# Softmax of a gated cross-attention block: row maxima subtracted on GpSimd, exponentials in two pieces a turn, row sums on VectorE

## The diff under test

ScalarE no longer takes the maximum as a bias and no longer accumulates row sums. GpSimd adds the negated maxima to all 16 rows in one operation on 128 x 1024; ScalarE then takes the exponentials of 512 columns at a time, two operations a turn; VectorE sums the rows in one reduction of 128 x 1024 ahead of its reciprocal. In GpSimd's program the new operation stands behind the normalisation of the turn before and ahead of the turn's other work. VectorE's next row maxima wait for the subtraction in place of the exponentials.

```diff
--- before.py
+++ after.py
@@ -255,7 +255,9 @@
         s_sc = sem("scores_done")
         s_msk = sem("scores_masked")
         s_max = sem("row_max_ready")
+        s_shift = sem("row_max_subtracted")
         s_exp = sem("exp_done")
+        s_rsum = sem("row_sums_ready")
         s_ri = sem("row_inverse_step")
         s_pn = sem("probs_normalised")
         s_pt = sem("probs_transposed")
@@ -872,10 +874,17 @@
                     pool.wait_ge(s_ri, u + 1)
                     pool.tensor_tensor(by_row(u), by_row(u), rinv[:].unsqueeze(2).to_broadcast([P, HP * NB, S]), ALU.mult).then_inc(s_pn, 1)
 
+                def subtract_max(u):
+
+                    pool.wait_ge(s_max, u + 1)
+                    pool.tensor_tensor(by_row(u), by_row(u), nmax[:].unsqueeze(2).to_broadcast([P, HP * NB, S]), ALU.add).then_inc(s_shift, 1)
+
                 for u in range(Q * G + 1):
                     g, q = u // Q, u % Q
                     if u >= 1:
                         normalise_probs(u - 1)
+                    if u < Q * G:
+                        subtract_max(u)
                     if u == 2:
                         pool.wait_ge(s_nprod, NNB)
                         pool.wait_ge(s_wmxp, 1)
@@ -963,11 +972,7 @@
 
                 def exponentials(u, hp):
 
-                    for batch in range(NB):
-                        i = hp * NB + batch
-                        one = sm[u % 2][:, hp, batch * S:(batch + 1) * S]
-                        e = act.activation(one, one, ACT.Exp, bias=nmax[:, i:i + 1], accum_out=rsum[:, i:i + 1])
-                    return e
+                    return act.activation(sm[u % 2][:, hp], sm[u % 2][:, hp], ACT.Exp)
 
                 def probs_copy(v):
 
@@ -995,7 +1000,7 @@
                     more = u + 1 < Q * G
                     if more:
                         xm_high(u + 1, 0)
-                    act.wait_ge(s_max, u + 1)
+                    act.wait_ge(s_shift, u + 1)
                     exponentials(u, 0)
                     if more:
                         xm_high(u + 1, 1)
@@ -1159,12 +1164,14 @@
                                              op0=ALU.mult, op1=ALU.add).then_inc(s_msk, 1)
                     dve.wait_ge(s_msk, u + 1)
                     if u >= 1:
-                        dve.wait_ge(s_exp, u)
+                        dve.wait_ge(s_shift, u)
                     dve.tensor_reduce(nmax[:], by_row(u), AX_X, ALU.max, negate=True).then_inc(s_max, 1)
 
                 def row_inverse(u):
 
                     dve.wait_ge(s_exp, u + 1)
+                    dve.tensor_reduce(rsum[:], by_row(u), AX_X, ALU.add).then_inc(s_rsum, 1)
+                    dve.wait_ge(s_rsum, u + 1)
                     if u >= 1:
                         dve.wait_ge(s_pn, u)
                     dve.reciprocal(rinv[:], rsum[:]).then_inc(s_ri, 1)
```

## The computation

```python
x = x + jnp.tanh(g_xattn[0]) * xattn(_layernorm(x), ctx_1024, mask, Wq, Wk, Wv, Wo)   # the change acts here
x = x + jnp.tanh(g_ffn[0]) * ffn(_layernorm(x), gate_w, gate_b, expert_bias, w_gate_up, w_down)
...
def xattn(text_hidden, vision_tokens, vision_mask, Wq, Wk, Wv, Wo):
    # 64 sequences of T_text = T_vis = 64; 16 heads of 128, 8 key/value heads
    scores = jnp.einsum('bhtd,bhsd->bhts', q, k) / scale
    scores = jnp.where(mask, scores, -jnp.inf)
    attn = jax.nn.softmax(scores, axis=-1)
    out = jnp.einsum('bhts,bhsd->bhtd', attn, v)
    return out.transpose(0, 2, 1, 3).reshape(B, T_text, N_HEADS * HEAD_DIM) @ Wo
```

## Where the time went without the edit

| what | value |
|---|---|
| time, median of 3 (lowest to highest) | 879.86 us (877.87 to 881.23) |
| the profiled execution | 878.3 us, span 876.4 us |
| TensorE (PE) busy | 796.6 us, 91% |
| VectorE (DVE) busy | 640.6 us, 73% |
| ScalarE (ACT) busy | 464.3 us, 53% |
| GpSimd (POOL) busy | 394.8 us, 45% |
| the exponentials with their sums (L969) | 170.1 + 97.8 us on ScalarE |

### One profiled run, no edit

The page is one execution under the profiler, slowest core; times in us unless marked ns, Lnnn a source line. Parts: engine busy times, 40 slices in busy tenths (PEclk is TensorE's granted clock), DMA queues, the critical chain, the costliest instruction groups (busy, mean ns, idle before and its releaser), DMA issues.

```text
span 876.4 us, 20893 instructions
## 1 busy us (share of the span) xinstructions
PE 796.6 (91%) x7117; PEld 590.3 (67%) x7118; DVE 640.6 (73%) x1356; ACT 464.3 (53%) x1535; POOL 394.8 (45%) x474
## 2 busy tenths in 40 slices
PE   4679799799999999999999997878879999999995
PEld 4356557476777767777677775656657777777774
DVE  4887879878978878978878878855785555555553
ACT  1386457376767767677676774534323333333331
POOL 2012223645544554654654553553474444444444
PEclk9898999899999999999999999899999999999999
DMA  8906511003003012011021020123367444442432
GB/s 269 312 3 213 190 34 31 1 1 102 6 21 89 1 41 68 2 57 51 1 71 37 1 71 10 50 73 50 57 134 139 79 77 69 77 66 52 70 66 25
DMA packets 58787, 60.69 MB, mean 69 GB/s; under 512 B 8913, under 2 KB 52561, under 8 KB 58705
## 3 DMA queue, kind: packets, MB, share of 16 engines
q1 hardware_dynamic: 42976, 42.19, 17.4%
q0 software_dynamic: 14304, 16.87, 11.2%
q10 hardware_dynamic: 1424, 0.55, 0.2%
HBM read 36.28 MB, written 25.13 MB: 70 GB/s over the span
## 4 chain that ended last, share of the span: by engine, by line
PE 71%; DVE 16%; ACT 5%; issue 3%; DMA 2%; POOL 2%; SPq 0%; DVEq 0%; ACTq 0%; POOLq 0%
PE banks L1571 17%; PE banks L1609 15%; PE banks L1706 13%; PE banks L1724 8%; PE banks L1639 5%; PE banks L1591 4%; PE banks L1623 2%; PE banks L1714 2%; DVE big L1176 2%; PE banks L1699 2%; DMA big<-in_wq_t 1%; ACT big L969 1%; DVE big L1148 1%; ACT big L983 1%; DVE stats L1085 1%
## 5 line engine op out<-in xcount | busy, mean ns | idle before, releaser
L914 POOL DMA_INDIRECT out<-big,mn x78 | 121.6, 1559 | 146.5 <-DVE big L1457 130.1
L1609 PE MATMUL banks<-mn,big 128*128 128x256 f16 x1536 | 181.0, 275 | 3.8 <-DVE big L1176 3.8
L1571 PE MATMUL banks<-xt_hi,mn 128*128 128x512 f16 x512 | 162.9, 390 | 21.4 <-DVE big L1176 15.8
L969 ACT ACTIVATE big<-big,nmax 128x64 f32<-128x64 f32 x512 | 170.1, 337 | 15.6 <-DVE nmax L1163 15.6
L1706 PE MATMUL banks<-big,mn 128*128 x936 | 168.0, 316 | 7.3 <-DVE mn L1449 4.0
L1609 PEld LDWEIGHTS banks<-mn,big 128*128 128x128 f16 x1536 | 151.7, 99 | 29.3 <-issue 4.4
L1036 ACT ACTIVATE mn<-banks,t_sc 128x352 f32<-128x352 f32 x78 | 43.3, 555 | 173.4 <-PE banks L1706 173.4
L957 ACT ACTIVATE big<-banks 128x1024 f16<-128x1024 f32 x64 | 64.9, 1014 | 120.1 <-PE banks L1571 120.1
L1706 PEld LDWEIGHTS banks<-big,mn 128*128 128x128 f16 x936 | 90.7, 99 | 46.4 <-issue 10.2
L873 POOL TENSOR_TENSOR big<-big,rinv 128x1024 f32<-128x1024 f32 x32 | 60.9, 1902 | 131.6 <-DVE rinv L1170 131.1
L1453 DVE TENSOR_TENSOR mn<-banks,mn 128x384 f16<-128x384 f32 x78 | 43.5, 557 | 100.2 <-ACT mn L1030 100.0
(11 more groups left out here) (222 smaller groups left out, 1261.9 us busy)
## 6 DMA issues: line engine op xcount, KB each, us to landing
mn<-expert_rows SPq DMA_DIRECT2D x78, 129.0 KB, 2.1
big<-in_w_gu_t SPq DMA_DIRECT2D x8, 704.0 KB, 7.0
out<-x_res SPq DMA_DIRECT2D x8, 512.0 KB, 5.3
x_res<-in_x SPq DMA_DIRECT2D x7, 512.0 KB, 8.5
expert_rows<-big SPq DMA_DIRECT2D x17, 129.0 KB, 3.1
big<-in_wq_t SPq DMA_DIRECT2D x4, 512.0 KB, 12.0
ctx_t_s<-in_ctx_t SPq DMA_DIRECT2D x8, 256.0 KB, 3.0
ctx_s<-in_ctx SPq DMA_DIRECT2D x8, 256.0 KB, 3.4
```

What stands on the lines that cost most here:

```text
L914: pool.indirect_dma_start(out_rows, bass.IndirectOffsetOnAxis(ap=xg[i][:, D + 1:D + 2].bitcast(I32), axis=0), ys[i], None, bounds_check=B ...
L969: e = act.activation(one, one, ACT.Exp, bias=nmax[:, i:i + 1], accum_out=rsum[:, i:i + 1])
L1571: mm = pe.matmul(xo_ps[:, hh, :], w[:, kc, h, :], r[:, kc, :], start=(n == 0), stop=(n == 3 * KC - 1))
L1609: mm = pe.matmul(acc[:, j, :], o[:, hh, j * P:(j + 1) * P], w[:, h, :], start=(h == 0 and n == 0 and j % 2 == 0), stop=(h == H - 1 and n = ...
```

## A guess before measuring

The prediction took TensorE to bound the kernel where the change acts. It summed 8.5 us lost to VectorE's reduction less 2.5 us gained from shorter exponentials to 6 us slower: 886 us, range 879 to 894.

## On the chip

Run time went up by 8.7%.

The changed kernel takes 954.77 us (median; 953.25 to 956.63) against 878.87 us for the kernel before, a ratio of 1.087 (95% interval 1.0825 to 1.0909): 75.9 us slower. The profiled execution has a span of 953.8 us.

A forecast was written before the change was run, and what follows sets the result against it.

The forecast's parts named there:

- GpSimd has room.: On GpSimd, each turn: one added operation like its normalisation, 1.9 us, was taken to fit.
- The row sums on VectorE's chain: VectorE's added reduction ahead of the reciprocal reaches the end in one turn of four: 1.2 us in seven groups, 8.5 us.
- ScalarE's relief worth nothing in the middle: Where TensorE bounds the kernel, about 4.1 us less ScalarE work a turn gains nothing unless ScalarE's end releases TensorE.
- The reading beside it: From 180 to 540 us, TensorE's only listed wait for VectorE is 3.0 us in five pieces.
- A gain of 2.5 us in the early turns and the last: Third turn: 2.65 us of exponentials become 0.6 plus 1.2, gaining 0.8; similar in second and last, about 2.5 in all.
- The strongest way to the other side: VectorE's wait for ScalarE at the chain's head shortens beyond the added reduction, leaving only the early turns' gain: 877 us.

## Afterwards

### Why the prediction was wrong

The prediction had 886 us, in a range of 879 to 894 us, by a sum of 8.5 us lost to the row sums and 2.5 us gained by the exponentials in early turns. The direction was right, the size wrong by more than ten times: the loss is 75.9 us.

**The main cause.** GpSimd's new subtraction has to wait for the row maxima, and the rest of GpSimd's work of the turn stands behind it in program order. So the weight splits, two of about 4.4 us in a turn with q = 3 (the fourth of a group's four turns), began 3.2 us behind the start of that turn's row maximum and no longer 3.7 us ahead of it. There they meet VectorE's operations on the context and the routing, whose inputs all lie in SBUF, and these wait for GpSimd's: four context rows took 5.83 us and not 1.10, the mask's bias 1.58 and not 0.41. In the fourth group the turn with q = 3 went from 15.67 to 22.20 us, and the one with q = 0, where a split meets the routing's small operations, from 14.92 to 16.84. TensorE, which waits for the routing behind them, stood 5.2 us in each of six groups, and ran for some us at a lower granted clock after it (0.65 against 1.00, its 16 head products 3.31 us and not 2.00). With nothing changed in the softmax, only GpSimd's other work put behind the maxima and an idle operation of about 2.2 us ahead of it, the kernel took 928.78 us (one timed execution) beside 876.94: 51.8 us against the change's 75.9. From the other side: with the splits out of the turns in both kernels, the change cost 28.6 us and not 75.9, so that 47 us hang on the splits, and the middle turns with q = 3 cost 0.26 us more and not 6.5, so that it is the splits and not the subtraction itself that hold VectorE there. With the splits left in and put ahead of the subtraction the changed kernel took 919.89 us, and with only the context rows moved to ScalarE (their factor from the mask, one everywhere, left out) 919.92 us in one timed execution.

The Trainium skill, "SBUF — State Buffer", section "Who interferes with whom", says that VectorE and GpSimd share a pair of ports under an exclusive lock, which VectorE takes for a fast-mode `tensor_scalar`, or for two SBUF inputs against a GpSimd operation that reads SBUF, and that `tensor_reduce` never contends. The traces agree in each: the held operations are of these forms and end with GpSimd's, while a reduction keeps its length (the row maximum 1.22 us in the kernel before, also where it runs beside a split), and so do the operations with an input in PSUM (684 ns after, 683 before).

**"GpSimd has room."** The prediction said that GpSimd could take one more operation of 1.9 us a turn, and its sum had no term for what this does to GpSimd's other work. This is the step that failed: that term was put at nothing, and the runs showed 47 to 52 us. The step was read from busy time, 44 of 80 us, and that much was true: the subtraction's 1.9 us a turn fitted. But GpSimd takes its work in program order, and behind the new wait the splits could only come later. The kernel before already held signs of the contact. Its context split (L1106, L1108), beside the last operations of a weight split, took 1.47 and 1.80 us, and with the splits out of the turns 0.48 and 0.75 us. And a `tensor_scalar` of 128 x 2 for the splits' scale (L643), 0.17 us at its shortest, took 1.69 us in each middle group and ended with GpSimd's normalisation (290.91 and 290.89 us).

**The row sums on VectorE's chain: 1.2 us in one turn of four.** Right. The turn with q = 2 went from 17.07 to 18.31 us, TensorE's longest wait there from 0.6 to 1.9 us, while it stayed at 17.13 us with GpSimd's order changed and no row sums on VectorE; with the splits out of the way a whole middle group went from 62.22 to 63.47 us. That is the full price of the change in a steady group, the subtraction's 1.9 us ahead of the exponentials included.

**ScalarE's relief worth nothing in the middle.** Right but for a quarter of a microsecond. ScalarE's busy time fell by 132.9 us, and the turn with q = 1, the only one that got shorter, went from 14.72 to 14.49 us. The reading beside it, that 3.0 us were TensorE's only listed wait for VectorE, left out one of 0.8 us for the routing positions, which changes nothing in the sum. The operations were sized right: 0.63 us for an exponential of 512 columns (0.6 predicted), 1.90 and 1.21 us for the other two.

**A gain of 2.5 us in the early turns and the last, from shorter exponentials on the chain.** Wrong in sign. The first group went from 74.0 to 84.9 us, and with the splits out of the turns in both kernels still from 73.0 to 84.6. Of this 6.2 us are the first turn (18.20 to 24.41): the first subtraction came 7.05 us behind GpSimd's reduction across partitions, a passage that had been hidden, and the row maxima it needs had been ready for 9.8 us. Putting the subtraction ahead of that reduction did not help (956.00 us), since the passage the other way took 5.95 us. In the turn in which the chain ran through the exponentials (u = 3, which the prediction calls the third), the trace before has VectorE waiting only 0.80 us for them, having worked until then on something else; so the shorter exponentials could give 0.8 us and not a chain's length, against 1.21 us more of work. The same turn also had a VectorE operation of 128 x 1 held by the subtraction itself, 1.78 us and not 0.69, and grew from 19.76 to 22.04 us. The last group, too, grew, from 52.08 to 53.86 us.

**The strongest way to the other side** (the chain's wait for ScalarE shortens by more than the reduction adds, 877 us) did not come: at the head of that chain VectorE waited for GpSimd's Newton steps (1.34 us at 287 us) and had no wait for ScalarE to lose.

What stays open: how the loss of the meetings divides between the waiting itself and the lower clock, and how much of the 51.8 us the idle operation's own meetings make. TensorE's idle time grew by 58.7 us and its busy time, for the same instructions, by 18.7 us; no run held the clock while keeping the waits.

### What to carry to other kernels

An operation with a wait, put into an engine's program ahead of other work, moves everything behind it: ask what those operations will then run beside, and look in the trace for forms whose mean length varies, since that is where two engines already get in each other's way. Between VectorE and GpSimd it is the operands that decide: in this kernel GpSimd's work did not lengthen VectorE's reductions or its operations with an input in PSUM, and held its `tensor_scalar` and two-input operations from SBUF to SBUF, each for up to the length of one of GpSimd's. And a train of instructions in a chain is worth only the wait at its end, not its length.

### What the runs showed of the hardware

- While GpSimd ran elementwise operations back to back, VectorE's `tensor_scalar` operations from SBUF to SBUF got through at about one for each of GpSimd's: four of 0.34 us took 5.83 us beside operations of 1.36 to 1.49 us. Small operations are held like large ones: one of 128 x 32 (0.19 us undisturbed) took 1.20 us, and one of 128 x 1 took 1.78 us beside the subtraction and ended with it (111.81 and 111.79 us). Reductions kept their length (1.22 us, in all 32 turns of both kernels). Of the two, VectorE lost more: GpSimd's splits went from 1.36 us to 1.54 and 1.69 us at most in the turn shown.
- GpSimd needed 7.05 us from a reduction across partitions to a `tensor_tensor` that had nothing to wait for (6.88 to 7.12 us in the four kernels with this order), and 5.95 us the other way, in the one run that shows it. A `memset` was not held up in this way: in the kernel with the idle operation one stood right behind the same reduction and began 0.25 us behind the reduction's start, and the `tensor_tensor` behind it came 7.72 us after its end. The Trainium skill, "GPSIMD Engine Reference", section "Instruction dispatch", puts the first call of a freshly loaded kernel of GpSimd at about 6 us more, with no instruction visible in the profile. The gaps here are of that size and as invisible, but the same kind of reduction had already run once in that execution, at 21.12 us, and whether code was loaded in them no trace here shows.
